# Tokenizer with long-row constants and half-by-half products, and q/k projections of two attentions as two tiles of 64 weight columns

## The chip, the cores and the metric

The kernel runs on the 8 cores of one Trainium2 chip. Each core takes two of the 16 images and does the whole network for them; no core waits for another. The metric is device microseconds of the slowest core, as the median of several runs. One run of each kernel is also profiled: its trace gives, per core, every instruction with its start, its duration and what it waited for.

## What is computed

A wavelet tokenizer turns each 112 x 112 image into 49 tokens of 192 channels, a class token is put ahead, and four blocks follow (an RWKV time mix and a GELU feed-forward; a split attention and a top-1 mixture of experts; a plain attention and a soft mixture of experts; a causal attention and a top-2 mixture of experts). The change touches the tokenizer and the q and k projections of the second and third block:

```python
loc = conv(x, pl_w, pl_b, stride=PATCH)
loc = dwconv(gelu(loc), pl_dw, pl_pw, pl_pwb)
g = wavelet_packet(x)
g = gelu(conv(g, pg_w1, pg_b1))
g = gelu(dwconv(g, pg_dw, pg_pw, pg_pwb))
glob = conv(g, pg_w2, pg_b2)
gate = 0.5 * (jnp.tanh(alpha) + 1.0)
h = (1.0 - gate) * loc + gate * glob
h = relu(dwconv(h, f1_dw, f1_pw, f1_pwb))
h = relu(dwconv(h, f2_dw, f2_pw, f2_pwb))
h = dwconv(loc + h, f3_dw, f3_pw, f3_pwb)
...
qkv = (x @ w_qkv.T)
q = x @ w_q; k = x @ w_k
```

`dwconv` is a 3 x 3 convolution of each channel by itself and then a 192 x 192 product over the channels. The result is normalized (`ln_g`, `ln_b`) and goes into the first block.

## The kernel before

The program is written by hand, engine by engine, with semaphores. Its stages follow each other, and within a stage the engines hand over to one another.

**Loads.** SP issues nearly all transfers on one queue, in program order. The tokenizer's come first: the patches, the Haar matrix, `vec` (96 rows of 464 bytes with all per-channel constants, the depthwise taps among them), the identity matrix, `pg_w1` in two halves, `pl_w` in two halves, `pw` in two halves. Then come the `consts`: `rows` (6,980 bytes, broadcast to 128 partitions), the class token twice, and five small ones (`live`, `mark`, `inb`, `wrouter`, `cmask`) of 8 to 204 bytes a partition; they count on `consts_loaded`. Behind them are the RWKV weights `w_kvro` and all later weights.

**Tokenizer.** The 192 channels are two halves of 96 partitions. Of each depthwise convolution TensorE makes half 1, as nine accumulating matmuls with diagonal matrices of the taps (`depthwise`, L271), and ScalarE copies the sums out (`convolved` in `tokenizer_act`, L334, L375). VectorE makes half 0, as nine multiply-adds in two chains, even and odd taps, and one addition (`conv`, L403, L405, L408). TensorE then makes the 192 x 192 product (`pointwise`, L279, four matmuls, two trace instructions each; for f3 L316), which waits for both halves (`dw_ev`, `dw_done`). The five convolutions are `pg`, `pl`, `f1`, `f2`, `f3`. The first two are independent of each other, the last three form a chain: ScalarE's or VectorE's evacuation of one product writes the next image (L359 and L444 for f1, L370 for f2, L461 for f3). Ahead of L370 ScalarE makes `ln_scale` (L366) and VectorE `ln_shift` (L455), which both wait for `consts_loaded`. `stay_warm` (L186) issues matmuls on zeros that nobody reads, so many as the table `WARM` says. The diagonal matrices are made by VectorE (pg), ScalarE (f2) and GpSimd (pl, f1, f3), one instruction a tap.

**Projections of an attention** (`attn_pe`). q and k are laid out in blocks of 128 output columns. The last 64 of the 192 channels of two blocks share one 128-row weight matrix, so a pair is two matmuls on 64 rows each (L816); the first 128 channels follow as one matmul a block (L824). Attention 1 has ten blocks, attention 2 twelve. ScalarE copies q out (L977), VectorE k (L1040).

All matmuls named here are fp32, and the trace shows each as two instructions.

Of the kernel before, what the change touches and what calls it, by code (L numbers as in the profile page):

```python
# [19 lines left out]
ALU = mybir.AluOpType  # L20
# [27 lines left out]
for _n, _w in [("f3_pwb", D), ("ln_g", D), ("ln_b", D), ("l1_b", D), ("l2_b", D), ("l2_b2", 4 * D),  # L48
# [5 lines left out]

EARLY = 11136
# [10 lines left out]
    "start": 8, "haar": 6, "tokenizer": (3, 3, 3, 2, 3, 1),  # L66
# [31 lines left out]
def vit_tower(nc, a, out):  # L98
    ctx = ExitStack()
    with ctx:  # L100
# [20 lines left out]
        ident = sb("ident", 128, 128)  # L121
        rows = sb("rows", 128, NROW)
        vec = sb("vec", DH, 2, NVEC)
        clsrow = sb("clsrow", 128, D)
        live = sb("live", 128, 2)
        ln_scale = sb("ln_scale", 128, D)
        ln_shift = sb("ln_shift", 128, D)
        inb = sb("inb", 128, 6)
        soft_high = sb("soft_high", 128, SOFT_HIGH)
        soft_high_at = nc.sbuf_base - 4 * SOFT_HIGH  # L130
        wrouter = sb("wrouter", 128, 2, 17)
        cmask = sb("cmask", 128, T)
# [8 lines left out]
        idle = sb("idle", 128, 256)[:, :].bitcast(BF16)  # L141

# [20 lines left out]
        def col(name, half):  # L163
# [3 lines left out]
            "vec_loaded patches_loaded haar_loaded pl_loaded0 pl_loaded1 pg_loaded0 pg_loaded1 pw_loaded0 pw_loaded1 "  # L167
            "consts_loaded kvro_loaded ffn_loaded zeroed rows_cleared folded "
            "dve_chain act_chain gate_ready warm_ready lines_ready dve_diagonal pool_diagonal act_diagonal weights_mixed "
# [22 lines left out]
        haar = cut(early, 2304, 128)  # L192
        pw = cut(early, 2816, 6, 2, D, rows=DH)
        RB = SIDE * NB
        NC = NP * NB
        patches = cut(early, 5120, 6, NC)
# [15 lines left out]
        MADE_BY = {"pg": ("dve", 1), "pl": ("pool", 1), "f1": ("pool", 2), "f2": ("act", 1), "f3": ("pool", 3)}  # L212
# [16 lines left out]

        PW = [("pg", dwo[1], 2), ("pl", dwo[0], 0), ("w2", g2, 4), ("f1", dwo[0], 0), ("f2", dwo[1], 2)]  # L230

        def tokenizer_pe(pe):
# [3 lines left out]
            pe.wait_ge(S["haar_loaded"], 16)  # L236
# [4 lines left out]
            stay_warm(pe, WARM["haar"], 4)  # L241

# [10 lines left out]
            pe.wait_ge(S["patches_loaded"], 16)  # L253
            for part in range(2):
                pe.wait_ge(S[f"pl_loaded{part}"], 16)
                for oh in range(2):
                    for k in range(3 * part, 3 * part + 3):
                        m = pe.matmul(ps[0:DH, oh, 0:NC], pl_w[:, k, oh * DH:oh * DH + DH], patches[:, k, :],
                                      start=k == 0, stop=k == 5)
                    if part == 1:  # L260
                        m.then_inc(S["conv_mm"], 1)
# [13 lines left out]
            def pointwise(i):  # L275
                _, src, bank = PW[i]
                for oh in range(2):
# [5 lines left out]
            def convolved(i, bank=4):  # L283
                stay_warm(pe, WARM["tokenizer"][i], bank)
                pe.wait_ge(S["dw_done"], i + 1)
                pe.wait_ge(S["dw_ev"], i + 1)
# [1691 lines left out]
```

## Time and profile before

| | |
|---|---|
| median of 3 runs | 239.06 us (237.93, 239.06, 239.15) |
| the profiled execution | 240.32 us |
| its span on the slowest core (7) | 238.4 us |
| spans of all cores | 235.2 to 238.4 us |
| TensorE busy | 220.6 us, 93% |
| VectorE busy | 118.8 us, 50% |
| ScalarE busy | 97.7 us, 41% |
| GpSimd busy | 56.1 us, 24% |
| chain that ended last | PE 72%, DVE 15%, DMA 4%, ACT 3% |

All rows below are of this one execution. Times within it count from the first instruction of the core. The span leaves out what lies around the program, 1.9 us here. TensorE's busy time includes 44.2 us of the matmuls on zeros, so a busy TensorE is not by itself the bound; the chain of waits tells which engine ended a stage.

### The profile page before, as it was taken

The numbers are of one execution on the slowest core, as the hardware profiler recorded it, in microseconds if no ns is written. First come the engines' busy times: TensorE is split into PE (matmuls) and PEld (weight loads), VectorE is DVE, ScalarE is ACT, GpSimd is POOL, SyncE is SP. The second block draws the span as 40 slices with busy tenths as digits, with TensorE's granted clock in tenths as the row PEclk, the third lists the DMA queues.
The fourth block names the chain that finished last, engine by engine and source line by source line (L and its number), as shares of the span: only waits on it lengthen the run. The fifth ranks groups of instructions, "written<-read, shape, count | busy, mean of one in ns | idle before, by whom it ended". The sixth has DMA issues, their size and how long they took to land.

```text
span 238.4 us, 4702 instructions; the slowest of 8 cores (235.2 to 238.4 us)
## 1 busy us (share of the span) xinstructions
PE 220.6 (93%) x1895; PEld 170.5 (72%) x1895; DVE 118.8 (50%) x339; ACT 97.7 (41%) x192; POOL 56.1 (24%) x76
## 2 busy tenths in 40 slices
PE   7689899889999999999999989889999989899794
PEld 3478568366868699999675748785867668579693
DVE  1683874933396441221527349786062352554633
ACT  2613234446247550011344357776163405562113
POOL 5796790620000220029473400000000001000000
PEclk9999999999979999999999999999999999999998
DMA  5999999996300095299799167000000000000000
GB/s 100 246 244 217 343 307 337 337 328 233 102 0 3 19 355 158 65 264 292 217 235 288 37 160 290 0 0 3 0 0 1 4 0 3 0 0 3 0 3 13
DMA packets 9622, 31.03 MB, mean 130 GB/s; under 512 B 1744, under 2 KB 3100, under 8 KB 9248
## 3 DMA queue, kind: packets, MB, share of 16 engines
q1 hardware_dynamic: 9456, 30.14, 43.4%
q10 hardware_dynamic: 144, 0.59, 0.8%
q8 instruction: 15, 0.25, 0.4%
q14 instruction: 7, 0.06, 0.1%
HBM read 30.64 MB, written 0.08 MB: 129 GB/s over the span
## 4 chain that ended last, share of the span: by engine, by line
PE 72%; DVE 15%; DMA 4%; ACT 3%; issue 2%; SPq 1%; DVEq 0%; ACTq 0%
PE ps L1162 10%; PE ps L1209 7%; PE ps L186 7%; PE ps L1196 5%; PE ps L1428 5%; DMA early<-in_pl_w 4%; PE ps L1448 4%; PE ps L824 3%; PE ps L585 3%; PE ps L1417 2%; DVE early L405 2%; PE ps L1418 2%; PE ps L816 2%; PE ps L864 2%; PE ps L1385 2%
## 5 line engine op out<-in xcount | busy, mean ns | idle before, releaser
L186 PE MATMUL ps<-idle 128*128 128x512 bf16 x169 | 44.2, 391 | 1.3 <-POOL idle L1741 1.3
L186 PEld LDWEIGHTS ps<-idle 128*128 128x128 bf16 x169 | 16.7, 101 | 16.6 <-issue 2.5
L181 ACT ACT_TABLE_LOAD x21 | 26.9, 1283 | 1.1 <-PEq L1969 0.7
L1162 PE MATMUL ps<-xm,big_w 128*128 128x102 f32 (+1 forms) x192 | 23.4, 271 | 0.0
L1229 ACT ACTIVATE early<-ps 128x408 f32<-128x408 f32 (+2 forms) x18 | 7.6, 422 | 38.1 <-PE ps L1196 30.4
L1162 PEld LDWEIGHTS ps<-xm,big_w 128*128 128x128 f32 (+1 forms) x192 | 21.6, 182 | 1.1 <-ACT xm L520 0.3
L1288 DVE TENSOR_TENSOR ht<-early,ps 128x408 f32<-128x408 f32 (+2 forms) x18 | 8.5, 471 | 27.2 <-ACT early L1229 19.5
L1209 PE MATMUL ps<-big_w,ht 128*128 128x192 f32 (+1 forms) x96 | 18.4, 331 | 1.3 <-DVE ht L1288 1.3
L1209 PEld LDWEIGHTS ps<-big_w,ht 128*128 128x128 f32 (+1 forms) x96 | 15.3, 190 | 1.6 <-DVE ht L1288 1.6
L1767 POOL MEMSET early<- 128x384 f32 x1 | 0.4, 418 | 63.5 <-DVE xn L510 63.5
L387 POOL TENSOR_SCALAR early<-ident,vec 96x96 f32<-96x96 f32 x27 | 14.2, 543 | 3.7 <-DMA ident<-in_ident 3.7
L1512 POOL TENSOR_TENSOR soft_w_low<-big_w,soft_w_high 97x1536 fp32r<-97x1536 f32 x4 | 13.8, 3440 | 3.9 <-DVE early L1096 3.6
L515 ACT ACTIVATE std<-mv,eps 128x1 f32<-128x1 f32 x9 | 2.7, 295 | 23.4 <-DVE mv L484 23.4
L1417 PE MATMUL ps<-xw,dispatch_high 128*128 128x384 f32 x32 | 11.4, 356 | 0.8 <-issue 0.8
L1508 POOL CAST soft_w_high<-big_w 97x1536 fp32r<-97x1536 f32 x4 | 5.8, 1462 | 25.8 <-DMA big_w<-in_soft_w 21.1
L1196 PE MATMUL ps<-xm,big_w 64*128 64x102 f32 (+1 forms) x192 | 11.9, 270 | 0.0
L1196 PEld LDWEIGHTS ps<-xm,big_w 64*128 64x128 f32 (+1 forms) x192 | 10.5, 178 | 1.7 <-issue 1.6
L1418 PE MATMUL ps<-xw,dispatch_low 128*128 128x384 f32 x32 | 10.8, 337 | 0.0
L1621 DVE TENSOR_TENSOR xw<-ps,xw 64x768 fp32r<-64x768 f32 x8 | 7.6, 955 | 4.7 <-ACT xw L1546 4.6
L405 DVE SCALAR_TENSOR_TENSOR early<-early,vec 96x98 f32<-96x98 f32 x35 | 9.4, 334 | 0.0
L1546 ACT ACTIVATE xw<-ps 64x768 fp32r<-64x768 f32 x8 | 6.4, 804 | 7.1 <-PE ps L1406 7.0
L1448 PEld LDWEIGHTS ps<-big_w,ht 128*128 128x128 f32 x48 | 7.7, 190 | 2.3 <-DVE ht L1632 2.3
(257 smaller groups left out, 420.5 us busy)
## 6 DMA issues: line engine op xcount, KB each, us to landing
big_w<-in_m_up SPq DMA_DIRECT2D x8, 768.0 KB, 18.9
big_w<-in_soft_w SPq DMA_DIRECT2D x8, 576.0 KB
big_w<-in_m_down SPq DMA_DIRECT2D x8, 384.0 KB, 20.8
big_w<-in_m_up SPq DMA_DIRECT2D x8, 288.0 KB, 6.7
attn_w<-in_a_qk SPq DMA_DIRECT2D x1, 1152.0 KB, 7.0
big_w<-in_m_down SPq DMA_DIRECT2D x8, 144.0 KB, 8.4
attn_w<-in_m_shared_up SPq DMA_DIRECT2D x1, 1152.0 KB, 9.0
attn_w<-in_a_qk SPq DMA_DIRECT2D x1, 960.0 KB, 16.2
```

Of the source, the lines that this page charges most:

```text
L181: act.activation(warm[:, c:c + 1], eps[:, :], fn)
L186: pe.matmul(ps[:, bank, :], idle[:, 0:128], idle, start=True, stop=True)
L387: ins = pool.tensor_scalar(diagonal[CONVS.index(name)][:, tap, :], ident[0:DH, 0:DH], w, None, ALU.mult)
L405: ins = v.scalar_tensor_tensor(to, x, w, to, ALU.mult, ALU.add)
L1162: m = pe.matmul(ps[0:rows_, 2 * (e % 2) + w, NT * m4:NT * m4 + NT], up[:, w, rows_ * m4:rows_ * m4 + rows_], tok(xm[:, 0, :])[:, :, 0:T], ...
L1196: m = pe.matmul(ps[0:rows_, 2 * (e % 2) + w, NT * m4:NT * m4 + NT], up[at, 2, rows_ * m4:rows_ * m4 + rows_], tok(xm[at, 1, :])[:, :, 0:T] ...
L1209: m = pe.matmul(ps[:, 4 + e % 2, 0:D], x[:, m4, :], down[:, m4, :], start=m4 == 0, stop=m4 == nc_ - 1)
L1417: pe.matmul(o, dt_hi[b][:, c0:c0 + 128], xw[q % 2][b][:, cols], start=True, stop=False)
L1418: m = pe.matmul(o, dt_lo[b][:, c0:c0 + 128], xw[q % 2][b][:, cols], start=False, stop=True)
L1428: m = pe.matmul(ps[64 * b:64 * b + 64, 6 + part, 0:384], ct[:, 2 * q + sc, TP * b:TP * b + TP], hid[2 * sc + b][:, 384 * part:384 * part + ...
L1448: m = pe.matmul(ps[:, 4, 0:D], ub[:, m6, :], soft_w[q][1][:, m6, :], start=m6 == 0, stop=m6 == 5)
L1512: pool.tensor_tensor(w1_lo[e], soft_w[e][0], w1_hi[e], ALU.subtract).then_inc(SS["w_split"], 1)
```

## The change

Six edits in the tokenizer and one in the attentions:

1. **Loads.** The Haar matrix is appended to the rows of the patches. `ident`, `vec`, `live`, `inb`, `wrouter` and `cmask` become one tensor `consts` of 128 rows of 1,348 bytes, loaded behind `pg_w1`. `w_kvro` is issued ahead of `rows`. `consts_loaded` now counts `rows`, the class token twice and `mark`.
2. **Products half by half.** `pointwise` begins with half 1 (TensorE's own, which waits for ScalarE's copy) and takes half 0 behind it, each with its own wait; f3's last product likewise. Output halves of the products are taken in an order `OUT_HALVES`, so that the half that TensorE needs next is ready first, and the depthwise matmuls of f1 and f3 wait for one output half instead of both.
3. **Order on TensorE.** The second half of the patch products goes behind the depthwise matmuls of pg.
4. **Taps.** ScalarE makes the first odd tap of each convolution (`begin_odd_taps`); VectorE keeps eight taps and the addition.
5. **Diagonals and mixes.** Nine diagonal matrices are one instruction with broadcast operands; GpSimd makes those of f2 too. The RWKV weight mixes on GpSimd are 6 instructions of 96x384 instead of 12 of 96x192.
6. **Warm matmuls** in the tokenizer: 1 at each place instead of 3, 3, 3, 2, 3, 1. The table load for Sqrt goes ahead of the last copy. VectorE's gate constants go behind its part of pg.
7. **Attentions 1 and 2.** Each q/k matmul of 128 weight columns becomes two of 64, on columns 0 to 63 and 64 to 127. Attention 3 stays.

```diff
 WARM = {
-    "start": 8, "haar": 6, "tokenizer": (3, 3, 3, 2, 3, 1),
+    "start": 8, "haar": 6, "tokenizer": (1, 1, 1, 1, 1, 1),
...
+        def make_diagonals(eng, name):
+            return eng.tensor_tensor(diagonal[CONVS.index(name)], ident[0:DH, 0:DH].unsqueeze(1).to_broadcast([DH, 9, DH]),
+                                     taps_of(name, 1).unsqueeze(2).to_broadcast([DH, 9, DH]), ALU.mult)
+
+        OUT_HALVES = [(0, 1), (1, 0), (1, 0), (0, 1), (1, 0)]
...
-            def pointwise(i):
+            def pointwise(i, conv=None):
                 _, src, bank = PW[i]
-                for oh in range(2):
-                    for k in range(2):
+                for k in (1, 0):
+                    if conv is not None:
+                        pe.wait_ge(S[("dw_done", "dw_ev")[k]], conv + 1)
+                    for oh in OUT_HALVES[i]:
                         m = pe.matmul(ps[0:DH, bank + oh, 0:NC], pw[:, i, k, oh * DH:oh * DH + DH], src[:, k, :],
-                                      start=k == 0, stop=k == 1)
-                    m.then_inc(S["pw_mm"], 1)
+                                      start=k == 1, stop=k == 0)
+                        if k == 0:
+                            m.then_inc(S["pw_mm"], 1)
...
+            def begin_odd_taps(i):
+                if i > 0:
+                    act.wait_ge(S["dw_done"], i)
+                name = CONVS[i]
+                act.activation(spread(odd_taps), window(CONV[name][0], 0, 0, 1), ACT.Copy, scale=tap(name, 0, 1))\
+                    .then_inc(S["odd_begun"], 1)
...
-                for tap in range(9):
-                    dy, dx = divmod(tap, 3)
-                    x = window(img, 0, dy, dx)
-                    w = vec[:, 0, TAPS[name] + tap:TAPS[name] + tap + 1]
-                    to = acc[tap % 2]
-                    if tap < 2:
-                        ins = v.tensor_scalar(to, x, w, None, ALU.mult)
+                for t in (0, 2, 3, 4, 5, 6, 7, 8):
+                    x = window(img, 0, *divmod(t, 3))
+                    to = acc[t % 2]
+                    if t == 0:
+                        ins = v.tensor_scalar(to, x, tap(name, 0, t), None, ALU.mult)
                     else:
-                        ins = v.scalar_tensor_tensor(to, x, w, to, ALU.mult, ALU.add)
-                    link(ins, behind=0 if tap == 8 else 1)
+                        if t == 3:
+                            v.wait_ge(S["odd_begun"], CONVS.index(name) + 1)
+                        ins = v.scalar_tensor_tensor(to, x, tap(name, 0, t), to, ALU.mult, ALU.add)
+                    link(ins, behind=0 if t in (0, 8) else 1)
...
-                    o, x, first = operands(pair[half], rows_, 1)
-                    pe.matmul(o, c.w_qk[rows_, len(c.blocks) + p, :], x, start=first, stop=False)
+                    bank, o, x, first = operands(pair[half], rows_, 1)
+                    for at, w in weight_columns(c):
+                        pe.matmul(ps[at:at + w, bank, o], c.w_qk[rows_, len(c.blocks) + p, at:at + w], x, start=first,
+                                  stop=False)
...
+        def weight_columns(c):
+            return [(0, 128)] if c.tag == "a3" else [(0, 64), (64, 64)]
...
-            sp.dma_start(patches, a["patches"]).then_inc(S["patches_loaded"], 16)
-            sp.dma_start(haar, a["haar"]).then_inc(S["haar_loaded"], 16)
-            sp.dma_start(vec[:, :, :], a["vec"]).then_inc(S["vec_loaded"], 16)
-            sp.dma_start(consts[0][0], consts[0][1]).then_inc(S["vec_loaded"], 16)
+            sp.dma_start(patches_and_haar, a["patches"]).then_inc(S["patches_loaded"], 16)
             for m2 in range(2):
                 sp.dma_start(pg_w1[:, m2, :, :], a["pg_w1"][:, m2, :, :]).then_inc(S[f"pg_loaded{m2}"], 16)
+            sp.dma_start(consts[:, :], a["consts"]).then_inc(S["vec_loaded"], 16)
...
+            sp.dma_start(w_kvro, a["w_kvro"]).then_inc(S["kvro_loaded"], 16)
             sp.wait_ge(S["zeroed"], 4)
-            for dst, src, signal in consts[1:]:
-                sp.dma_start(dst, src).then_inc(S[signal], 16)
-            sp.dma_start(w_kvro, a["w_kvro"]).then_inc(S["kvro_loaded"], 16)
+            sp.dma_start(rows[:, :], a["rows"].partition_broadcast(128)).then_inc(S["consts_loaded"], 16)
```

How the instructions move, first on SP's queue from the `pl_w` loads on, before:

```order
L1693 DMA early<-in_pl_w 128x576 x2
L1696 DMA early<-in_pw 96x1152 x2
L1699 DMA rows<-in_rows 128x1745 [waits zeroed]
L1699 DMA clsrow<-in_cls 2x192 x2
L1699 DMA live<-in_live 128x2
L1699 DMA xt_store<-in_mark 1x2x128
L1699 DMA inb<-in_inb 128x6
L1699 DMA wrouter<-in_wrouter 128x34
L1699 DMA cmask<-in_cmask 128x51
L1700 DMA attn_w<-in_w_kvro 96x1536
```

and in the change, from the first transfer on:

```order
L1716 DMA early<-in_patches 128x716
L1718 DMA early<-in_pg_w 128x576 x2
L1719 DMA consts<-in_consts 128x337
L1722 DMA early<-in_pl_w 128x576 x2
L1725 DMA early<-in_pw 96x1152 x2
L1726 DMA attn_w<-in_w_kvro 96x1536
L1728 DMA rows<-in_rows 128x1745 [waits zeroed]
L1730 DMA clsrow<-in_cls 2x192 x2
L1731 DMA xt_store<-in_mark 1x2x128
```

`w_kvro` (96 x 1,536 numbers of 4 bytes, 576 KB) now stands ahead of `rows`, and the four small loads are gone from behind it.

Then on TensorE, from the pg products to the warm matmuls behind pg, before (L248 pg products, L258 patch products, L271 depthwise, L186 matmuls on zeros, L279 product of pg):

```order
L248 MATMUL ps<-early 96x98 x12
L258 MATMUL ps<-early 96x98 x12
L271 MATMUL ps<-early 96x98 x9
L186 MATMUL ps<-idle 128x512 x3
L279 MATMUL ps<-early 96x98 x4
```

and in the change (L276, L266, L291, L302 and L193 are the same five):

```order
L276 MATMUL ps<-early 96x98 x12
L266 MATMUL ps<-early 96x98 x6
L291 MATMUL ps<-early 96x98 x9
L266 MATMUL ps<-early 96x98 x6
L302 MATMUL ps<-early 96x98 x4
L193 MATMUL ps<-idle 128x512
```

The depthwise matmuls of pg stand between the two halves of the patch products, each of which waits for its own half of `pl_w`, and one matmul on zeros is left, behind the product.

Last on ScalarE, from the copies of `mixed` (L359, now L387) to the relu that writes f2's image (L370, now L400), before:

```order
L359 ACTIVATE early<-ps,small 96x98 [waits pw_mm,gate_ready]
L359 ACTIVATE early<-ps,small 96x98 [waits pw_mm]
L362 ACTIVATE early<-ps,vec 96x98 x2
L334 ACTIVATE early<-ps 96x98 [waits dw_mm]
L366 ACTIVATE ln_scale<-rows,live 128x192 [waits consts_loaded]
L370 ACTIVATE early<-ps,vec 96x7x14 [waits pw_mm,dw_done]
```

and in the change:

```order
L387 ACTIVATE early<-ps,small 96x98 [waits pw_mm,gate_ready]
L387 ACTIVATE early<-ps,small 96x98 [waits pw_mm]
L390 ACTIVATE early<-ps,consts 96x98 x2
L365 ACTIVATE early<-early,consts 96x98 [waits dw_done,img_mixed]
L358 ACTIVATE early<-ps 96x98 [waits dw_mm]
L396 ACTIVATE ln_scale<-rows,consts 128x192 [waits consts_loaded]
L400 ACTIVATE early<-ps,consts 96x7x14 [waits pw_mm,dw_done]
```

The tap on ScalarE (L365) is new; the wait for `consts_loaded` keeps its place directly ahead of the relu.

## Rows read from the trace of the kernel before

**Rows 1.** Cores: span and mean granted clock, the two longest.

```profile
core 1: 237.6 us, clock 0.997
core 7: 238.4 us, clock 0.989
```

**Rows 2.** Chain of waits, core 7, 11 to 34 us: start, length, what.

```profile
4.01 9.95 DMA early<-in_pl_w
...
14.00 1.26 PE ps L258 x12
15.26 1.54 PE ps L271 x18
16.80 0.65 PE ps L186 x3
17.45 0.68 PE ps L279 x8
...
19.67 0.65 PE ps L186 x3
...
20.76 0.76 ACT early L359 x2
```

**Rows 3.** Timeline, core 7: first work behind three transfers, idle time and its releaser.

```profile
4.34 0.84 DVE L417 TENSOR_TENSOR split_w<-early 128x294 f32<-128x294 f32 x2 [3.47 <-DMA early<-in_patches]
...
8.56 1.26 PE L248 MATMUL ps<-early 128*96 128x98 f32 x12 [1.08 <-DMA early<-in_pg_w]
...
12.18 1.23 PE L258 MATMUL ps<-early 128*96 128x98 f32 x12 [0.57 <-DMA early<-in_pl_w]
```

**Rows 4.** Chain of waits again, core 7: pieces of f1, f2 and f3.

```profile
22.18 0.53 DVE early L403 x2
...
28.46 0.59 PE ps L279 x4
...
29.18 0.57 DVE early L461 x2
...
32.44 0.92 PE ps L316 x4
```

**Rows 5.** Timeline, core 7: ScalarE and GpSimd ahead of f2.

```profile
24.15 0.44 ACT L366 ACTIVATE ln_scale<-rows,live 128x192 f32<-128x192 f32 x1
...
25.29 1.04 POOL L621 TENSOR_SCALAR split_w<-attn_w,vec 96x192 f32<-96x192 f32 x1 [3.78 <-DMA attn_w<-in_w_kvro]
...
25.35 0.62 ACT L370 ACTIVATE early<-ps,vec 96x98 f32<-96x98 f32 x2 [0.75 <-PE ps L279]
```

**Rows 6.** Timeline, core 1: the same place.

```profile
23.80 0.44 ACT L366 ACTIVATE ln_scale<-rows,live 128x192 f32<-128x192 f32 x1
...
25.67 0.76 POOL L621 TENSOR_SCALAR split_w<-attn_w,vec 96x192 f32<-96x192 f32 x1 [3.19 <-DMA attn_w<-in_w_kvro]
```

**Rows 7.** DMA issues, core 7: KB, and us from issue to landing.

```profile
attn_w<-in_w_kvro SPq DMA_DIRECT2D x1, 576.0 KB, 13.8
```

**Rows 8.** Chain of waits, core 7, whole span: TensorE in blocks two to four.

```profile
60.41 2.41 PE ps L824 x20
...
89.01 1.32 PE ps L1209 x8
...
120.22 1.53 PE ps L816 x23
121.75 2.88 PE ps L824 x24
...
205.45 0.91 PE ps L902 x24
```

**Rows 9.** Instruction groups of GpSimd: busy us, mean ns, idle before.

```profile
L387 POOL TENSOR_SCALAR early<-ident,vec 96x96 f32<-96x96 f32 x27 | 14.2, 543 | 3.7 <-DMA ident<-in_ident 3.7
L1512 POOL TENSOR_TENSOR soft_w_low<-big_w,soft_w_high 97x1536 fp32r<-97x1536 f32 x4 | 13.8, 3440 | 3.9 <-DVE early L1096 3.6
```

**Rows 10.** Stretches, core 7: busy us of PE, PEld, DVE, ACT, POOL; clock; DMA share, GB/s.

```profile
66.10:69.50 3.40, 3.40 (x11) 2.52 (x12) 3.33 (x10) 0.82 (x3) 0.00 (x0) 0.50 0.00 0
```

More of the change, by code:

```diff
@@ L52 @@
 NROW = _at
+CONSTS = {}
+_at = 0
+for _n, _w in [("ident", 128), ("vec", 2 * NVEC), ("live", 2), ("inb", 6), ("wrouter", 34), ("cmask", T)]:
+    CONSTS[_n] = (_at, _w)
+    _at += _w
+NCONST = _at
 EARLY = 11136
@@ L141, in vit_tower @@
         idle = sb("idle", 128, 256)[:, :].bitcast(BF16)
+        ident, live, inb, cmask = (cut(consts, CONSTS[n][0], CONSTS[n][1]) for n in ("ident", "live", "inb", "cmask"))
+        vec = cut(consts, CONSTS["vec"][0], 2, NVEC, rows=DH)
+        wrouter = cut(consts, CONSTS["wrouter"][0], 2, 17)
         xt = xt_store[0:DH, :, 1:1 + NX]
@@ L241, in tokenizer_pe, with patch_products @@
             stay_warm(pe, WARM["haar"], 4)
+            def patch_products(part):
+                pe.wait_ge(S[f"pl_loaded{part}"], 16)
+                for oh in range(2):
+                    for k in range(3 * part, 3 * part + 3):
+                        m = pe.matmul(ps[0:DH, oh, 0:NC], pl_w[:, k, oh * DH:oh * DH + DH], patches[:, k, :],
+                                      start=k == 0, stop=k == 5)
+                    if part == 1:
+                        m.then_inc(S["conv_mm"], 1)
             for m2 in range(2):
@@ L251, in tokenizer_pe @@
                         m.then_inc(S["conv_mm"], 1)
-            pe.wait_ge(S["patches_loaded"], 16)
-            for part in range(2):
-                pe.wait_ge(S[f"pl_loaded{part}"], 16)
-                for oh in range(2):
[L257 to L261, printed above, removed]
+            patch_products(0)
             def depthwise(name):
@@ L441, in tokenizer_dve @@
             v.wait_ge(S["dw_mm"], 2)
-            for half in range(2):
-                v.wait_ge(S["pw_mm"], 5 + half)
+            for n, half in enumerate(OUT_HALVES[2]):
+                v.wait_ge(S["pw_mm"], 5 + n)
                 v.scalar_tensor_tensor(window(img_a, half), spread(ps[0:DH, 4 + half, 0:NC]), gate[:, half:half + 1],
@@ L619, in rwkv_pool @@
             for i, m in enumerate(("mk", "mv", "mr")):
[L620 to L624 removed]
+                now = vec[:, :, VEC[m]:VEC[m] + 1].to_broadcast([DH, 2, D])
+                past = small[0:DH, 8:14].rearrange("p (h m) -> p h m", h=2)[:, :, i:i + 1].to_broadcast([DH, 2, D])
+                pool.tensor_tensor(w_mix[:, 0, i, :, :], w_kvro[:, i, :, :], now, ALU.mult)
+                pool.tensor_tensor(w_mix[:, 1, i, :, :], w_kvro[:, i, :, :], past, ALU.mult)\
+                    .then_inc(S["weights_mixed"], 1)
         def rwkv_numerator(pool):
@@ L822, in attn_pe @@
                 for block in group:
-                    o, x, _ = operands(block, slice(0, 128), 0)
-                    m = pe.matmul(o, c.w_qk[:, c.blocks.index(block), :], x, start=False, stop=block is group[-1])
+                    bank, o, x, _ = operands(block, slice(0, 128), 0)
+                    for at, w in weight_columns(c):
+                        m = pe.matmul(ps[at:at + w, bank, o], c.w_qk[:, c.blocks.index(block), at:at + w], x, start=False,
+                                      stop=block is group[-1])
                 m.then_inc(c.sems["qk_mm"], 1)
```

157 lines of the change are left out of this document (73 added, 84 removed).

## The prediction

> **What bounds the kernel now.** I looked first at the cores. Core 7 is the slowest of the profiled execution and core 1 the next [rows 1]; the shortest has 235.2. The chain names transfers for 4% of the span and only at its start, so I take it that the cores differ by how late the first 25 us of transfers let them leave the tokenizer, and are alike behind it. The time of that execution is 240.32 us, 1.26 above the median of the three runs (239.06); the sum below is made against its core 7 and the gain then taken off the median.
>
> The chain of waits on core 7 starts with a transfer: the second half of `pl_w` lands at 13.96. Behind it TensorE does twelve patch instructions (1.26), pg's depthwise (1.54), three matmuls on zeros (0.65), pg's product (0.68), then the same for pl, whose depthwise ends at 19.67, until ScalarE's L359 starts at 20.76 [rows 2]. From there f1, f2 and f3 hand over between VectorE's nine taps and the product behind them [rows 4]. In the attentions TensorE's q and k products stand on the chain [rows 8].
>
> The view that decides is another one: where ScalarE waits for `consts_loaded`. On core 7 L366 starts at 24.15 straight behind its predecessor, so the `rows` had landed by then, and `w_kvro`, which follows them on the queue, ends GpSimd's wait at 25.29 [rows 5]; issue to landing it took 13.8 us [rows 7]. On core 1 the two are at 23.80 and 25.67 [rows 6].
>
> **The change, part by part, on core 7.**
>
> *Ahead of f1.* TensorE now uses the time in which it waited for `pl_w`. The first half's products began at 12.18 as soon as their load landed [rows 3]. In the change the queue is shorter ahead of it by two small loads, longer by what `consts` adds. Patches landed by 4.34 and the first `pg_w1` half by 8.56: 459.5 KB in 4.2 us, 109 KB/us, of which 171.5 KB are rows of at most 512 bytes. The next two halves, 576 KB in long rows, took 8.56 to 12.18: 159 KB/us [rows 3]. At that rate the 459.5 KB would have taken 2.9 us, so shorter packets cost between 0 and 1.3 us. I take 0.5 for the first `pl_w` half (new start 11.7, since 168.5 KB of `consts` go ahead of it). Then come its six matmuls, 1.26, pg depthwise 1.54, second half 1.26 (landed long since), pg product 0.68, one matmul 0.22, pl depthwise 1.54, and 0.66 to L359 (1.09 before, with two matmuls on zeros more, 0.43): 18.8. L359 comes 2.0 us earlier; 1.4 if the load is no earlier, 2.7 if it is 1.3 earlier.
>
> *VectorE's taps.* One of ten instructions leaves: of the two that opened a convolution (0.53, L403) [rows 4] one stays, but it is now waited for, so I take 0.1 a convolution, between a loss of 0.3 (ScalarE begins its tap only behind its own two evacuations, 0.62 in L370 [rows 5]) and a gain of 0.25.
>
> *Products half by half.* A product was 0.59 until f2's first output half was done and L461 could start at 29.18 [rows 4]. With half 1 made ahead, one matmul instead of two stands behind VectorE's last addition: 0.2 a convolution. f3's product was four instructions in 0.92; two remain behind the wait, so 0.35.
>
> *The wait for `rows`.* Without it ScalarE would reach `ln_scale` at 24.15 - 2.0 - 0.1 = 22.05. But `rows` now stand behind `w_kvro`. By the shapes of the loads the bytes ahead of and with them, 3,995 KB (358 + 576 + 168.5 + 576 + 864 + 576 + 872.5 + 4), equal those that were through when `w_kvro` landed (3,980 KB), so `rows` land where `w_kvro` landed, about 25.2, less what the short rows cost: two loads ahead, and four small ones behind. With 0 to 1.4 us for that, I take 1.0, the upper half, as five loads of 128 short rows are gone in all: 24.2. ScalarE then waits 2.1 us, makes `ln_scale` (0.44) and starts the relu at about 24.75, against 25.35 [rows 5]. So of 2.2 us gained ahead only **0.6** are left there; the bounds are 0.35 later (landing at 25.2) and 2.2 earlier (no wait). The Trainium skill ("DMA: Bandwidth & Descriptors", Specifications) has it that transfers reach line rate from 512 bytes a row on. By that the identity and the Haar rows cost nothing extra, only `vec` and the small loads do, and the relu would start near 25.1, 0.25 earlier. The loads speak against it [rows 3], as the stretch with the 512-byte rows was the slow one, though they cannot tell which load was slow.
>
> *f2 and f3.* Behind the relu nothing waits for a load: two convolutions at 0.1, f2's product 0.2, f3's 0.35: **0.75**, between 0.2 and 1.3. TensorE's fewer matmuls on zeros give nothing there, as it waited for VectorE.
>
> *GpSimd.* A tap took 0.54 [rows 9], so nine take 4.9. One instruction of 864 elements costs, from 3.44 us for 1,536 [rows 9], about 1.9; four of them end well before f3 at 26, and the RWKV mixes, which start once `w_kvro` lands (now earlier), are hidden as before. If broadcasting cost as much as nine taps, f3's matrices would be 2 us late; I give that little weight. VectorE's single instruction for pg, and its gate constants, lie ahead of waits. The moved table load (some 1.5 us with its warm-up) ends about when f3's last copy is due: 0 to 0.2.
>
> *Projections.* 24 instructions with 128 weight columns took 2.88 us, 120 ns each; 8 instructions with 192 moving columns took 1.32, 0.86 ns a column [rows 8]. So 102 and 128 moving columns need 88 and 110 ns, and the 120 are set by the weights. With 64 weight columns in two tiles side by side a pair needs the larger of 60 and 88 or 110. Attention 1 (6 k and 4 q blocks, two instructions each) gains 0.46 us, attention 2 (6 and 6) 0.50. The copies behind take part of it: I take **0.55** of 0.96, between 0 and 0.96. The pairs on 64 rows (67 ns an instruction in 1.53 us for 23 [rows 8]) already run two at a time; I take nothing there.
>
> Sum on core 7: 0.6 + 0.75 + 0.55 = 1.9 us. Core 1 has `rows` at 25.67 - 1.0 = 24.6 and gains some 1.2, which leaves it at 236.4, core 7 at 236.5. The median goes from 239.06 to **237.1 us**.
>
> **Rivals.**
>
> *The rows come before they are needed.* If short rows had slowed the whole queue by 3 us, `rows` land near 22 and the relu starts 2.2 earlier: 2.2 + 0.75 + 0.55 = 3.5, so 235.6. For it: all cores drew on the memory at once, and the slow stretch [rows 3]. Against: no row shows short packets cost more than 1.3. Chance 0.20.
>
> *The queue gains nothing.* `rows` land at 25.2, the relu starts 0.35 later than before, and 0.75 + 0.55 remain: 0.95, so 238.1. The change then doesn't do in the tokenizer what it says. Chance 0.11.
>
> *TensorE's clock falls in the new gap.* Between f1's product and the relu TensorE has one matmul on zeros and some 2 us without work. The granted clock was at 0.50, the lower level of 1.2 GHz, for 3.4 us in attention 1 [rows 10], while products and VectorE's reductions shared the stage. In the tokenizer f2's depthwise would take 3.1 instead of 1.54 and its product twice as long, which passes VectorE's 2.4 by about 1.2 us with the copy: 238.3. Against: core 1 has a mean of 0.997 over its whole span [rows 1], so it had no such fall, but there three matmuls on zeros stood. Chance 0.18.
>
> *The column tiles take turns* (slower). Two tiles on the same rows share the row group. If one's weights are not loaded under the other's matmul, attention 1 needs 2 x (12 x 88 + 8 x 110) ns = 3.87 us against 2.41 and attention 2 4.75 against 2.88, and the pairs on 64 rows twice their 67 ns times 20 and 24: 2.9 more. That is 6.2 us; with 1.35 from the tokenizer, 243.9. It turns into a loss once a pair takes over 120 ns. The Trainium skill ("TensorE: Matmul & The Clock Gate", Part 3, What overlaps and what doesn't) says that weight loads overlap running matmuls only where the row group differs, which is this rival. Against: 24 instructions of two tiles of 64 columns on all 128 rows took 0.91 us, 38 ns each [rows 8], so the trace disagrees. Chance 0.06.
>
> **How the numbers follow.** The forecast has 0.45. A measurement of this kernel can tell about 0.5%, 1.2 us: faster means under 237.9. The forecast's own bounds run from 236.2 to 238.0, nine tenths of it faster; the first rival is; of the clock's case about a quarter is; the queue's case is not: 0.41 + 0.20 + 0.04 = 0.65. Slower by over 0.5% are the column tiles, and a twentieth where the clock falls twice: 0.08. The rest, 0.27, is no change. The range takes in the first rival and the clock's case: 235.3 to 238.9.
>
> **What would show it.** In the profile of the change: ScalarE's L396 has an idle time released by the transfer of `rows`, about 2 us on core 7 and under 0.5 on the quick cores; L387 starts near 18.8; L291 of pg lies ahead of the second patch half; an f-stage is 0.3 us shorter; L857 takes 45 to 55 ns an instruction. I am wrong if L396 starts straight behind its predecessor on the slowest core (first rival), if the granted clock is 0.5 between 20 and 33 us, or if L857's group is longer than L824's was.

## The result, and the profile after

The change takes **248.5 us** (median of 4 runs, 247.75 to 248.63) against 239.11 for the kernel before on the same chip (4 runs, 237.93 to 239.33): a ratio of 1.0396, with a 95% interval of 1.0346 to 1.0445. The forecast was 237.1, and slower by over 0.5% had a chance of 0.08. Medians here are of all executions, and a ratio is of the fast ones alone, in which neither die was held at a lower clock and the time was within 1.5% of the shortest. The profiled execution took 248.63 us. Its cores, four of the eight:

```profile
core 0: 246.5 us, clock 0.943
core 1: 241.0 us, clock 0.983
core 2: 241.0 us, clock 0.983
core 7: 246.2 us, clock 0.942
```

Before, the means lay between 0.989 and 1.000, and the slowest core was core 7 as well [rows 1]. So two things ask for an answer: what makes even the quick cores 5 us slower than the quick cores of before, and what costs cores 0 and 7 five more.

The chain of waits of core 7 in the tokenizer (start, length, what) has VectorE's taps (L438) and then TensorE's matmuls:

```profile
10.73 0.37 DVE early L438
...
12.34 4.23 DVE early L438 x6
...
19.21 4.33 DVE early L438 x6
...
23.88 2.28 PE ps L302 x12
...
26.58 3.01 PE ps L291 x18
...
32.04 3.25 PE ps L291 x18
...
37.67 2.95 PE ps L291 x18
...
40.95 0.92 PE ps L337 x4
```

Two convolutions' taps, pg and pl, are on the chain with more than 4 us each; before, pg and pl were not there with VectorE at all [rows 2]. Behind them a depthwise of 18 instructions takes 3 us, where it took 1.54 [rows 2]. The stretches of the same core (busy us of PE, PEld, DVE, ACT, POOL; granted clock; DMA share, GB/s) show why:

```profile
12.40:16.50 4.10, 1.92 (x23) 1.75 (x21) 4.10 (x7) 0.93 (x3) 3.11 (x2) 1.00 1.00 237
16.60:23.80 7.20, 5.64 (x28) 4.69 (x28) 6.95 (x17) 1.29 (x4) 4.84 (x6) 0.50 1.01 316
23.90:40.40 16.50, 16.50 (x87) 13.90 (x88) 8.96 (x36) 5.16 (x14) 0.00 (x0) 0.50 1.01 333
```

TensorE was busy for 1.92 of 4.10 us while VectorE was busy all the time; then the granted clock went to the lower of its two levels (0.50, 1.2 GHz) and stayed there until 40.4 us, though TensorE was busy throughout the last 16.5 us of it. The other cores fall in the same place, from 17.2 to 22.7 us on: core 0 for as long, the other six for 6.8 to 10.2 us in all. So the quick cores lose by both, and cores 0 and 7 lose five more by how long the clock stays down.

What the taps waited for stands in the instruction groups of the quick core 2 (count, busy us, mean ns of one). First VectorE's taps between 10.8 and 15.55 us, then the taps between 18.35 and 23.25 with the groups of GpSimd that run beside them:

```profile
L438 DVE SCALAR_TENSOR_TENSOR early<-early,consts 96x98 f32<-96x98 f32 x3 | 4.9, 1670 | 0.0
```

```profile
L438 DVE SCALAR_TENSOR_TENSOR early<-early,consts 96x98 f32<-96x98 f32 x6 | 4.8, 871 | 0.0
```

```profile
L653 POOL TENSOR_TENSOR split_w<-attn_w,small 96x384 f32<-96x384 f32 x3 | 2.5, 839 | 0.0
L652 POOL TENSOR_TENSOR split_w<-attn_w,consts 96x384 f32<-96x384 f32 x3 | 2.5, 835 | 2.8 <-DVE small L464 2.8
```

The timeline of GpSimd on core 7 gives the length of one instruction of nine diagonals (start, length):

```profile
12.26 1.65 POOL L245 TENSOR_TENSOR ht<-consts 96x864 f32<-96x864 f32 x1
```

A tap of 98 numbers takes 1.67 us beside an instruction of GpSimd that takes 1.65, and 0.87 beside one that takes 0.84. VectorE does one tap for each instruction of GpSimd, and each ends about 0.1 us behind it. Where GpSimd is idle, in f1 to f3, a tap takes 0.31. It goes the other way round too: on core 2 GpSimd's first instruction starts at 8.26 us, 0.05 behind VectorE's own for pg's diagonals (1.05 us long), and the first two together take 4.09 us, where the last two take 1.64 each.

### The profile page after: what moved, and what is told of

Read it like the earlier page. It is cut to its first block, busy times and chain, and to the rows that moved or that the text cites. A ratio compares the mean times of both kernels' runs of the same rounds, so it can differ in the third digit from the quotient of the medians.

```text
span 246.5 us, 4795 instructions; the slowest of 8 cores (241.0 to 246.5 us)
## 1 busy us (share of the span) xinstructions
PE 226.1 (92%) x1958; PEld 177.8 (72%) x1974; DVE 124.1 (50%) x326; ACT 97.0 (39%) x188; POOL 43.9 (18%) x47
## 4 chain that ended last, share of the span: by engine, by line
PE 76%; DVE 16%; ACT 4%; issue 3%; POOL 0%; DVEq 0%; ACTq 0%; POOLq 0%
PE ps L1200 9%; PE ps L193 9%; PE ps L1247 7%; PE ps L1234 5%; PE ps L1466 5%; DVE early L438 4%; PE ps L291 4%; PE ps L1486 4%; PE ps L857 2%; PE ps L615 2%; PE ps L1455 2%; PE ps L302 2%; PE ps L1456 2%; PE ps L1423 1%; PE ps L847 1%
## 5 line engine op out<-in xcount | busy, mean ns | idle before, releaser
L193 PE MATMUL ps<-idle 128*128 128x512 bf16 x144 | 40.0, 403 | 2.6 <-POOL idle L1772 1.3
L193 PEld LDWEIGHTS ps<-idle 128*128 128x128 bf16 x160 | 16.4, 106 | 17.0 <-issue 3.6
L438 DVE SCALAR_TENSOR_TENSOR early<-early,consts 96x98 f32<-96x98 f32 x35 | 16.5, 536 | 0.5 <-DVE early L438 0.3
L545 ACT ACTIVATE std<-mv,eps 128x1 f32<-128x1 f32 x9 | 2.6, 294 | 24.4 <-DVE mv L514 24.4
L302 PE MATMUL ps<-early 96*96 96x98 f32 x40 | 7.9, 370 | 4.7 <-DVE early L441 4.3
L291 PEld LDWEIGHTS ps<-early 96*96 96x96 f32 x72 | 10.8, 251 | 0.9 <-DVE early L491 0.4
L291 PE MATMUL ps<-early 96*96 96x98 f32 x72 | 11.3, 342 | 0.2 <-issue 0.2
L302 PEld LDWEIGHTS ps<-early 96*96 96x96 f32 x40 | 6.6, 264 | 6.4 <-DVE early L441 4.7
L1456 PE MATMUL ps<-xw,dispatch_low 128*128 128x384 f32 x32 | 10.8, 337 | 0.0
L1546 POOL CAST soft_w_high<-big_w 97x1536 fp32r<-97x1536 f32 x4 | 5.9, 1467 | 25.8 <-DMA big_w<-in_soft_w 20.4
```

The costliest lines, as they stand in the source:

```text
L193: pe.matmul(ps[:, bank, :], idle[:, 0:128], idle, start=True, stop=True)
L291: m = pe.matmul(ps[0:DH, 6 + i % 2, 0:NC], diagonal[i][:, tap, :], window(CONV[name][0], 1, dy, dx), start=tap == 0, stop=tap == 8)
L302: m = pe.matmul(ps[0:DH, bank + oh, 0:NC], pw[:, i, k, oh * DH:oh * DH + DH], src[:, k, :], start=k == 1, stop=k == 0)
L438: ins = v.scalar_tensor_tensor(to, x, tap(name, 0, t), to, ALU.mult, ALU.add)
L1456: m = pe.matmul(o, dt_lo[b][:, c0:c0 + 128], xw[q % 2][b][:, cols], start=False, stop=True)
```

## What was tried

**Theory A**: an instruction of GpSimd with two tensor operands (edit 5) shuts VectorE's taps out while it runs; TensorE then waits, and its clock falls behind that. **Theory B**: the fewer matmuls on zeros (edit 6) let the clock fall, whatever VectorE does. **Theory C**: the tiles of 64 columns (edit 7) cost the clock in attention 1. All ratios are to the kernel before on the same chip.

**GpSimd with one tensor operand** (gpsimd_taps_single; f2's nine diagonals, which GpSimd also made, are one instruction on VectorE):

```diff
-            for name in ("pl", "f1", "f2", "f3"):
+            for name in ("pl", "f1", "f3"):
...
-                make_diagonals(pool, name).then_inc(S["pool_diagonal"], 1)
+                for t in range(9):
+                    ins = pool.tensor_scalar(diagonal[CONVS.index(name)][:, t, :], ident[0:DH, 0:DH], tap(name, 1, t), None,
+                                             ALU.mult)
+                ins.then_inc(S["pool_diagonal"], 1)
...
-                pool.tensor_tensor(w_mix[:, 0, i, :, :], w_kvro[:, i, :, :], now, ALU.mult)
+                    pool.tensor_scalar(w_mix[:, 0, i, half, :], w_kvro[:, i, half, :], col(m, half), None, ALU.mult)
```

> GpSimd's work in the form of before: nine multiplications by one scalar for each convolution's diagonals (pl, f1, f3) and twelve for the weight mixes; f2's diagonals are one instruction on VectorE behind its pl taps. All else as in the change, one matmul on zeros at each place included. Theory A (an instruction of GpSimd with two tensor operands shuts VectorE's taps out while it runs, TensorE then waits, and its clock falls because it waits): VectorE's taps take 0.24 us from start to start everywhere, the f3 product starts at 28 to 30 us instead of 36 to 41, the granted clock stays at 1.0 in the tokenizer on most cores, and the time is 235 to 238 us. Theory B (the two matmuls on zeros that are missing at each place let the clock fall, whatever VectorE does): the taps are quick too, but the clock still falls between 17 and 30 us, and the time stays above 241.

Measured: a median of 241.13 us, 1.0038 (0.9997 to 1.0079); the executions lie between 237.99 and 243.65 but for one far off, and the profiled one is the lowest of them. In its profile the cores take 233.5 to 236.3 us. The rows are of core 3, from the groups (taps between 9 and 31 us), the timeline (ScalarE) and the chain. ScalarE's wait for `consts_loaded` is put down to `mark`, the last transfer that counts on it, right behind the rows:

```profile
L439 DVE SCALAR_TENSOR_TENSOR early<-early,consts 96x98 f32<-96x98 f32 x35 | 9.8, 344 | 0.3
```

```profile
18.63 0.75 ACT L387 ACTIVATE early<-ps,small 96x98 f32<-96x98 f32 x2 [0.90 <-PE ps L302]
...
22.89 0.46 ACT L396 ACTIVATE ln_scale<-rows,consts 128x192 f32<-128x192 f32 x1 [0.27 <-DMA xt_store<-in_mark]
```

```profile
19.41 0.55 DVE early L477 x2
...
20.59 1.76 PE ps L291 x18
...
29.92 1.09 PE ps L337 x4
```

Theory A's mechanism is met in the profile: the 35 taps take 0.34 on average (0.52 on core 7 of the change), the f3 product starts at 28.1 to 29.9 us on the eight cores, and the clock is 1.0 in the tokenizer on all of them, with one matmul on zeros at each place. 3.6% of the time are back with this one edit. The time itself is above the 238 that was expected as the upper end. The other executions left no trace, but each core's mean clock is on record: in three of them (240.66 to 241.14 us) the longest core has 0.961 to 0.971, and in all twelve of the same kernel with the old zeros (singles_zeros_back, below) no core is under 0.985. So the clock was low for longer there, on some core. Where in the span is not known, and theory B is not excluded for this part.

**The zeros back** (zeros_back), all else as in the change:

```diff
-    "start": 8, "haar": 6, "tokenizer": (1, 1, 1, 1, 1, 1),
+    "start": 8, "haar": 6, "tokenizer": (3, 3, 3, 2, 3, 1),
```

> The change with the old numbers of matmuls on zeros in the tokenizer (3, 3, 3, 2, 3, 1), all else as in the change. Theory A: VectorE's taps of pg and pl are as slow as in the change (a mean of 0.45 us or more over the 35), the f3 product cannot start before 34.5 us on any core; the clock falls less, so the slowest core gains some, and the time is 240 to 246 us. Theory B: the clock does not fall in the tokenizer and the time is at or below 238 us.

Measured: 245.13 us, 1.0255 (1.0206 to 1.0303). The chain of core 2 still has the taps, and TensorE at full speed behind them:

```profile
20.14 4.33 DVE early L438 x6
...
24.81 1.27 PE ps L302 x12
...
26.52 1.78 PE ps L291 x18
```

The f3 product starts at 35.0 to 37.8 us. Theory A expected 34.5 or later and 240 to 246 us, theory B 238 or less: B falls as the root. The zeros are worth 1.4%, 3.4 us, of the change's loss; ahead of the f3 product the clock is low for 10.2 us at most on a core, where the change has 23.9.

**Only the mixes, and only the diagonals, with one operand** (mixes_single, diagonals_single). The two halves of the first experiment's diff, each by itself.

> The change with the weight mixes alone as twelve instructions with one tensor operand; the diagonals of pl, f1, f2 and f3 stay one instruction each with two. Theory A: the first three taps of pg take 1.65 us each as in the change, since three diagonals run beside them (4 us lost), pl's taps 0.24; L387's first copy near 21.5 us instead of 24.7, the f3 product at 32 to 34 at full clock; with a fall of the clock 34 to 36; time 238.5 to 243 us. Theory B: as the change, 246 or more.

> The change with the diagonals alone as nine instructions with one tensor operand (f2's one instruction on VectorE); the six weight mixes keep two. GpSimd is then busy with diagonals until about 25 us, and the mixes follow beside VectorE's taps of f2 and f3. Theory A: the taps of pg, pl and f1 take 0.24 us; six of f2's and f3's taps take 0.88, 3.8 us lost; f3 product at 32 to 34 us at full clock, up to 36 with a fall; time 238.5 to 243 us. Theory B: as the change, 246 or more.

Measured: 241.96 us, 1.0100 (1.0061 to 1.0139), as expected, and 243.64, 1.0174 (1.0126 to 1.0221), 0.6 us above what was expected. In the first only the diagonals have two operands: against 1.0038 with neither they cost 0.6%, 1.5 us. In the second only the mixes have: 1.4%, 3.3 us. Both together cost 3.6%, 8.6 us. The two don't simply add, and the clock goes with that: in the change it is low until 40.4 us on core 7, and in mixes_single no later than 26.7 on any core.

The second of these kernels also shows which of VectorE's instructions are shut out, since GpSimd's six mixes lie beside several kinds there. Groups of core 2 of diagonals_single between 24.54 and 29.24 us, VectorE's and GpSimd's:

```profile
L439 DVE SCALAR_TENSOR_TENSOR early<-early,consts 96x98 f32<-96x98 f32 x3 | 2.5, 878 | 0.0
L442 DVE TENSOR_TENSOR early<-early 96x98 f32<-96x98 f32 x1 | 0.8, 770 | 0.0
L494 DVE SCALAR_TENSOR_TENSOR early<-ps,small,early 96x98 f32<-96x98 f32 x2 | 0.5, 312 | 0.6 <-PE ps L302 0.6
L435 DVE TENSOR_SCALAR early<-early,consts 96x98 f32<-96x98 f32 x1 | 0.3, 310 | 0.0
```

```profile
L655 POOL TENSOR_TENSOR split_w<-attn_w,consts 96x384 f32<-96x384 f32 x3 | 2.6, 852 | 0.0
L656 POOL TENSOR_TENSOR split_w<-attn_w,small 96x384 f32<-96x384 f32 x3 | 2.5, 834 | 0.0
```

The taps and the last addition (L442), which read two tensors from SBUF, take 0.88 and 0.77. L494 reads one of its two from PSUM (`ps`), and L435 reads only one: they take 0.31, though all three lie beside the last of the six. The Trainium skill ("SBUF — State Buffer", Who interferes with whom) has this as a rule: an instruction of VectorE with two SBUF inputs contends with one of GpSimd that reads SBUF, and the later of them waits for the whole of the other. By that rule every instruction of GpSimd that reads SBUF would do it; the trace agrees for those with two tensor operands only. In the kernel before, GpSimd read SBUF beside the same taps with one tensor and one scalar a row, and here are the groups of core 7 between 25.28 and 28.45 us:

```profile
L405 DVE SCALAR_TENSOR_TENSOR early<-early,vec 96x98 f32<-96x98 f32 x7 | 1.9, 334 | 0.0
```

```profile
L621 POOL TENSOR_SCALAR split_w<-attn_w,vec 96x192 f32<-96x192 f32 x2 | 2.1, 1036 | 3.8 <-DMA attn_w<-in_w_kvro 3.8
L622 POOL TENSOR_SCALAR split_w<-attn_w,small 96x192 f32<-96x192 f32 x2 | 1.8, 884 | 0.0
```

Seven taps at 0.33 within four instructions of about 1 us each: nobody is shut out, a tap is at most stretched a little.

**The same thing put into the kernel before** (before_gpsimd_two_operands), with nothing else of the change:

```diff
-                for tap in range(9):
...
-                    ins = pool.tensor_scalar(diagonal[CONVS.index(name)][:, tap, :], ident[0:DH, 0:DH], w, None, ALU.mult)
-                ins.then_inc(S["pool_diagonal"], 1)
+                pool.tensor_tensor(diagonal[CONVS.index(name)], ident[0:DH, 0:DH].unsqueeze(1).to_broadcast([DH, 9, DH]),
+                                   vec[:, 1, TAPS[name]:TAPS[name] + 9].unsqueeze(2).to_broadcast([DH, 9, DH]),
+                                   ALU.mult).then_inc(S["pool_diagonal"], 1)
...
-                    pool.tensor_scalar(w_mix[:, 0, i, half, :], w_kvro[:, i, half, :], col(m, half), None, ALU.mult)
+                pool.tensor_tensor(w_mix[:, 0, i, :, :], w_kvro[:, i, :, :], now, ALU.mult)
```

> The kernel before with one thing of the change: GpSimd makes the nine diagonals of pl, f1 and f3 as one instruction each, and the weight mixes as six, all with two tensor operands. Theory A: the six mixes, 5 us in all, run when w_kvro has landed (21 to 25 us) beside VectorE's taps of f1, f2 or f3, of which six take 0.88 us instead of 0.24: 3.8 us lost, and 1 to 3 more where TensorE's clock then falls; the time is 242 to 246 us. The three diagonals lie before f1, where TensorE sets the pace, and cost under 1. Theory B: VectorE is not what matters, and the time stays within 1 us of before, 238 to 240.

Measured: 246.11 us, 1.0279 (1.0221 to 1.0337), just above the 242 to 246 that was expected. The diagonals, to which under 1 us was given, seem to cost more on some cores: on cores 3, 4 and 6 the clock falls at 12.2 to 12.6 us already, and they reach L359 at 21.8 to 22.5 us, where the kernel before has all cores there at 18.0 to 20.8. On core 0 the taps of f1 are on the chain with 4.22 us, and the clock falls behind them although all the old matmuls on zeros are there (chain, then two stretches):

```profile
22.92 4.22 DVE early L404 x7
...
29.45 3.25 PE ps L271 x18
```

```profile
20.00:27.00 7.00, 4.48 (x40) 3.31 (x39) 5.15 (x11) 1.97 (x7) 4.83 (x6) 1.00 1.01 311
27.60:34.40 6.80, 6.80 (x36) 5.67 (x37) 3.30 (x16) 0.93 (x3) 0.00 (x0) 0.50 1.01 324
```

**The fewer zeros alone in the kernel before** (before_fewer_zeros; the table line above, the other way round):

> The kernel before with the sixth edit's table alone: one matmul on zeros at each place of the tokenizer instead of 3, 3, 3, 2, 3, 1. gpsimd_taps_single and singles_zeros_back, which differ in these numbers, stood at 1.0038 and 0.9935 of before, with no fall of the clock in the tokenizer of either profiled run. If the fewer zeros by themselves let the clock fall there, where VectorE is not shut out: granted clock 0.50 for 3 to 7 us between 15 and 32 us on some cores, f1's to f3's matmuls half as fast in it, 1 to 3 us slower than before. If they matter only behind a VectorE that is shut out: 0.3 to 0.7 us faster than before, as 0.65 us of zeros leave the chain in two places ahead of f1, and no fall.

Measured: 0.9996 (0.9971 to 1.0021), and no fall in the tokenizer of the profiled run on any core. Neither a loss nor a gain: in the order of work of before, the fewer zeros by themselves cost nothing.

**The projections**, undone in the change (wide_projections, the diff) and alone in the kernel before (before_column_tiles, the diff of edit 7):

```diff
-            return [(0, 128)] if c.tag == "a3" else [(0, 64), (64, 64)]
+            return [(0, 128)]
```

> The change with q and k projections of 128 weight columns in all attentions, as before; all else as in the change. If the pairs of 64-column tiles are the gain that was forecast (48 ns an instruction, 0.55 us from the f3 product to the end): 0.5 to 1 us slower than the change, about 249. Rival C (the tiles let the clock fall in attention 1 near 70 us and cost more than they give): the clock does not fall there on any core and the time is 1 to 3 us shorter than the change.

> The kernel before with the seventh edit alone: q and k products of attentions 1 and 2 as pairs of 64 weight columns. Forecast: 48 ns an instruction, 0.55 us less from the f3 product to the end, so 0.4 to 0.7 us faster than before. Rival C (tiles make the clock fall oftener or longer in attention 1): two falls there on some core, 206 us or more from the f3 product to its end, and no gain in the time or a loss of up to 1 us.

Measured: the first 1.0305 (1.0206 to 1.0403), which overlaps the change's own interval, so it settles nothing by its time. Its stage behind the tokenizer does show the gain: on cores without a fall of the clock there, 205.3 to 205.4 us pass from the f3 product to the end, and 204.6 to 204.7 in the change. The second is 238.27 us, 0.9960 (0.9933 to 0.9987): a gain of 0.3 to 1.6 us where 0.4 to 0.7 was expected. In its profile the clock falls in attention 1 on four of the eight cores, once on each; in the kernel before, with 128 columns, it fell there on six, core 7 among them [rows 10]. In the change it falls there on four, and in wide_projections on two. The counts go both ways, and the time does not bear theory C out.

**What is best of both** (singles_zeros_back). One operand on GpSimd and the old zeros together:

> GpSimd's work with one tensor operand an instruction (as in the run gpsimd_taps_single) and the old numbers of matmuls on zeros in the tokenizer. Theory A, now with what that run showed (taps quick, f3 product at 28.1 to 29.9 us, no fall of the clock in the tokenizer of the profiled run, yet runs between 238 and 242): the matmuls on zeros lie beside VectorE's taps but for the two more behind pg's product, 0.43 us; f3 product at 28.5 to 30.5, the clock at 1.0 up to 60 us in every run, so the runs differ less, and the time is 237 to 239 us. If the fewer zeros were no part of the loss, the time is the same as that of gpsimd_taps_single or 0.4 more.

Measured: 238.06 us, **0.9935** (0.9906 to 0.9965), a little faster than the kernel before. Its f3 product starts at 28.9 to 29.7 us on all cores. It is 1% below the same kernel with fewer zeros, whose longest cores had the lower mean clocks named above. As the fewer zeros cost nothing in the kernel before, and the profile of the kernel with fewer has no fall in the tokenizer, where and why they matter in this order of work stays open. In this kernel f1's diagonals were late: on core 4 GpSimd, which makes pl's nine and f1's nine one by one, ends the eighteenth at 20.17 us, and TensorE starts f1's depthwise at 20.27, though f1's image was done at 19.38 (chain):

```profile
18.83 0.55 DVE early L477 x2
19.38 0.89 issue
20.27 1.74 PE ps L291 x18
```

So pl's nine went into one instruction again (pl_in_one, the rest single). On top of that, the rows also went ahead of `w_kvro` (pl_in_one_rows_first); and, without that, two more matmuls on zeros went into attention 1's scores (pl_in_one_zeros_a1). The diff has the three in this order:

```diff
+            make_diagonals(pool, "pl").then_inc(S["pool_diagonal"], 1)
+            for name in ("f1", "f3"):
...
-            sp.dma_start(w_kvro, a["w_kvro"]).then_inc(S["kvro_loaded"], 16)
             sp.wait_ge(S["zeroed"], 4)
...
+            sp.dma_start(w_kvro, a["w_kvro"]).then_inc(S["kvro_loaded"], 16)
...
-    ... "scores": {"a1": (0, 0, 0, 0), ...
+    ... "scores": {"a1": (0, 1, 0, 1), ...
```

> As the run singles_zeros_back, but GpSimd makes pl's nine diagonals in one instruction with two tensor operands, ahead of VectorE's taps of pg; those of f1 and f3 and the weight mixes stay at one operand. In singles_zeros_back the nine of f1 were done only at 19 to 20 us, and TensorE began f1's depthwise up to 0.9 us after its image was there. Theory A: the one instruction ends near 11 us and shuts out one or two of pg's taps, up to 1 us, where the second half of the patch products covers it; f1's diagonals are done by 17 us, and the f3 product comes 0.3 to 0.7 us earlier; 0.2 to 0.7 us faster than singles_zeros_back. If pg's taps turn out to be on the path there, no gain or a loss up to 0.5 us.

> As pl_in_one, with rows, the class token and mark issued ahead of w_kvro, as before the change. If the wait for the rows costs what the prediction said (ln_scale held back by their transfer on the slow cores, some 0.3 to 1.5 us there, nothing on the quick ones): ln_scale starts straight behind its predecessor on every core, and the time is 0 to 0.7 us less than pl_in_one; w_kvro lands at 20 to 24 us, before GpSimd has done f3's diagonals, and costs nothing. If the rows come early in either order: the same time within 0.3.

> As pl_in_one, with one matmul on zeros more behind the second and the fourth group of scores in attention 1, where the clock falls on some cores near 62 to 70 us. Each stands on the path, 0.22 us, so 0.44 us more on every core; where it keeps the clock at 1.0, the stretch from the f3 product to the end is 205.3 us on every core, instead of 204.9 on some and 205.5 to 207 on others. Since the slowest core counts: 0 to 0.6 us faster than pl_in_one if the falls go, 0.4 slower if they stay.

Measured: 0.9929 (0.9901 to 0.9958), 0.9925 (0.9897 to 0.9952) and 0.9990 (0.9957 to 1.0024). The first two cannot be told from 0.9935, though each did what it was made for. In pl_in_one TensorE starts f1's depthwise straight behind the image (chain, core 2), and ScalarE still waits for the rows on some cores (timeline, same core):

```profile
18.44 0.33 DVE early L478
18.77 0.04 issue
18.81 1.78 PE ps L291 x18
```

```profile
21.41 0.46 ACT L396 ACTIVATE ln_scale<-rows,consts 128x192 f32<-128x192 f32 x1 [0.53 <-DMA xt_store<-in_mark]
```

With the rows first, `ln_scale` starts 3.1 us behind the first copy of `mixed` on all eight cores; in pl_in_one that was 3.1 to 4.9. The third missed in the other direction, 0.6% slower than pl_in_one: in its profile the clock fell in attention 1 on all eight cores, and 206.0 to 207.7 us passed from the f3 product to the end, where pl_in_one has it on seven cores and 204.7 to 205.9 us.

## Why the prediction was wrong

**The step that failed** is the one on GpSimd: four instructions of nine diagonals "end well before f3" and the mixes "are hidden as before". Its sizes held (1.65 us measured, 1.9 estimated). But it asked only whether GpSimd would be done in time, and never what runs beside it: VectorE's taps of pg and pl, and these stopped.

The trace of the kernel before had the sign, in the first block. Two of VectorE's instructions of one form and size, both with two SBUF tensors, take 0.36 and 0.68 us on core 7; the second lies beside GpSimd's L633, which also has two tensor operands (no broadcast ones). It is 0.68 or 0.69 on all eight cores:

```profile
L694 DVE TENSOR_TENSOR split_w<-split_w 96x204 f32<-96x204 f32 x1 | 0.4, 361 | 0.0
L695 DVE TENSOR_TENSOR split_w<-split_w 96x204 f32<-96x204 f32 x1 | 0.7, 683 | 0.0
L633 POOL TENSOR_TENSOR split_w<-split_w 96x204 f32<-96x204 f32 x1 | 0.6, 617 | 0.1
```

What the step cost: on core 7, link by link, L387's first copy, at 20.76 before [rows 2] and forecast at 18.8, came at 24.62, 3.9 us later instead of 2.0 earlier; from there to the f3 product it took 16.3 us (24.62 to 40.95) against 11.7 (20.76 to 32.44 [rows 2, 4]), 4.6 more, at the lower clock; from the f3 product to the end 205.3 instead of 206.0. The sum, 3.9 + 4.6 - 0.7 = 7.8, is the difference of the two spans, 246.2 and 238.4.

```profile
24.62 0.75 ACT L387 ACTIVATE early<-ps,small 96x98 f32<-96x98 f32 x2 [3.10 <-PE ps L302]
...
29.77 0.44 ACT L396 ACTIVATE ln_scale<-rows,consts 128x192 f32<-128x192 f32 x1
```

**Ahead of f1.** Without GpSimd's two operands L387 came at 16.9 to 18.6 us on the eight cores, where the kernel before has L359 at 18.0 to 20.8. The forecast for the latest core, 18.8, was right in kind, and hidden by the other step.

**f1 to f3.** From L387's first copy to the f3 product the forecast had 0.85 us less, apart from the rows (0.1 for f1, 0.75 for f2 and f3). In pl_in_one_rows_first, where no core waits for the rows, it takes 10.7 to 11.0 us, and 11.7 to 12.1 before: about 1.0 less. This term held too, with the old matmuls on zeros.

**The wait for the rows.** In the change L396 starts straight behind its predecessor, the second of the rows above: ScalarE comes there at 29.8 us only. The prediction said that this would prove it wrong, and named the first rival for it. The rival had the landing right on this core: the rows and what counts with them were there by 20.4 us (22.1 on the latest core), not at 24.2, and so ahead even of the 22.05 at which the forecast had ScalarE. As ScalarE was late anyway, this changed nothing in the time. Where f1 is in time, the wait is there on some cores: 0.27 and 0.53 in the two rows shown, 1.7 us on the worst core of pl_in_one. So 2 us was too much, and taking the wait away gave nothing that can be told (0.9925 against 0.9929).

**The clock.** "The granted clock is 0.5 between 20 and 33 us" was a condition of being wrong, and it came true. The rival had neither the place nor the cause: it put the fall between f1's product and the relu, and on every core the clock first fell at 16.5 to 22.7 us, ahead of L387 (24.4 to 24.9 us) and so of f1's image, while TensorE waited for VectorE's taps of pg or pl. Behind taps held up it falls with all the old zeros too (before_gpsimd_two_operands). With the taps quick and one matmul on zeros in the rival's gap, the profile of gpsimd_taps_single has no fall there on any core; the executions without a trace leave it open whether it sometimes falls. A price of 1.2 us was far too low, since the clock, once down, stayed there through everything up to f3 on two cores.

**Projections.** The chain in attentions 1 and 2 (core 0), for the 2.41 in attention 1 and the 1.53 and 2.88 in attention 2 of before [rows 8]:

```profile
69.20 2.07 PE ps L857 x40
...
128.27 1.46 PE ps L847 x44
129.72 2.51 PE ps L857 x48
```

That is 52 ns an instruction, within the 45 to 55 of the forecast; together, with the pairs on 64 rows (L847), for which nothing was taken, 0.78 us less. In before_column_tiles 204.4 to 204.5 us pass from the f3 product to the end on cores without a fall of the clock, against 205.1 to 205.2 before: 0.7 of it arrives, 0.55 was forecast. The rival that the tiles take turns is out: at 88 and 110 ns for each of a pair it would take over 170 ns, and a pair takes 104. The Trainium skill's sentence on it ("TensorE: Matmul & The Clock Gate", Part 3, What overlaps and what doesn't) does not hold for these tiles: both share the row group, and weight loads lie under running matmuls on the same 128 rows (one from 69.36 to 69.50 us under a matmul from 69.27 to 69.52).

## What to carry to other kernels

Before you merge small instructions of one engine into a large one of another form, list what the neighbour engine runs in that stretch and which operands both read; "it is off the critical path" is a statement about its end, not about whom it stops meanwhile. Look in the trace that you have for one instruction form with two lengths, and for what ran beside the longer one. VectorE's instructions with two SBUF tensors and GpSimd's with two tensor operands don't go side by side here; one operand in PSUM, or a scalar for the second, lets them. And a wait on an engine that feeds TensorE can be paid twice, once as the wait and once as TensorE's clock behind it.

## What the runs showed of the hardware

- GpSimd's tensor-with-tensor multiplication holds up a VectorE instruction with two SBUF tensors for its whole length (0.87 us a tap beside 0.84, 1.67 beside 1.65); its tensor-with-scalar multiplication doesn't (0.33).
- One instruction of GpSimd over 96 x 864 took 1.65 us, nine over 96 x 96 some 4.9 [rows 9]; the short way is the one that cost time.
- TensorE's clock stayed at the lower level for 23.9 us on core 7, with TensorE busy in 22.2 of them. More matmuls on zeros did not always help: in attention 1's scores two more went with more and longer stretches at 0.50.
